# Two graph layers with norms: GpSimd's second subtraction of h waits for the mixed K instead of the second pair of norm factors

### Which function is being tuned?

```python
x = layernorm(x + L0(x, adj, bias))          # L0: top-k similarity graph over the 512 nodes
# second layer, h = x, for each item b
z_l = h @ W_lang.T;  z_g = h @ W_grav.T;  v = h @ W_V.T
A_l = relu(cosine(z_l, z_l)) * not_eye
A_g = exp(-d2(z_g, z_g) / (2 * sigma**2)) * not_eye
K = w_l * rows_to_one(A_l * causal) + (1 - w_l) * rows_to_one(A_g * causal)
x = layernorm(h + (K @ v) @ W_O.T)
```

### Which lines change?

The wait ahead of GpSimd's subtraction for item 1 names another semaphore. Item 0's wait and those inside `low_h` stay, and the subtractions of items 2 and 3 follow in order behind that of item 1.

```diff
                     if b == 0:
                         pool.wait_ge(s["cl_ready"], g + 1)
                     elif b == 1:
-                        pool.wait_ge(s["ln1_ready"], g * 2 + 4)
+                        pool.wait_ge(s["k_ready"], g + 1)
                     low_h(g + 1, 1 - slot, b)
```

### What does the profiler show before the change?

How to read it: one execution, slowest core, us unless ns; L and a number is a source line. 1 busy time by engine, 2 the same in 40 slices (tenths; PEclk the granted TensorE clock), 3 DMA queues, 4 the chain that set the end, 5 groups by cost and what they waited for, 6 DMA issues and landing times.

```text
span 924.2 us, 18552 instructions
## 1 busy us (share of the span) xinstructions
PE 896.2 (97%) x6706; PEld 534.8 (58%) x6706; DVE 751.5 (81%) x1681; ACT 573.9 (62%) x1069; POOL 317.2 (34%) x306
## 2 busy tenths in 40 slices
PE   8999999999999999999999999999999999999995
PEld 6777886565555555555565655555655555555452
DVE  5887488868888888888888888888888888888867
ACT  6987676696565565656656565656565757472623
POOL 4888263054232323232323232324241424240300
PEclk9999999999999999999999999999999999999998
DMA  7553221101423232333332323232323332331311
GB/s 307 197 185 140 86 93 32 62 1 35 81 81 82 71 88 77 82 80 79 80 80 79 95 63 87 72 92 69 108 59 114 52 107 60 100 58 58 58 46 46
DMA packets 105113, 79.55 MB, mean 86 GB/s; under 512 B 81904, under 2 KB 82032, under 8 KB 103152
## 3 DMA queue, kind: packets, MB, share of 16 engines
q1 hardware_dynamic: 105072, 79.02, 31.1%
HBM read 42.80 MB, written 16.81 MB: 64 GB/s over the span
## 4 chain that ended last, share of the span: by engine, by line
PE 34%; DVE 20%; issue 9%; DMA 9%; ACT 8%; POOL 3%; SPq 2%; DVEq 0%; ACTq 0%; POOLq 0%
PE bank L261 7%; PE bank L263 7%; PE bank L262 7%; DMA arena<-in_x 4%; PE pair L261 4%; PE pair L263 4%; PE pair L262 4%; DMA arena<-rn_dram 2%; DVE arena L1783 2%; POOL arena L442 2%; DMA arena<-arena 2%; DVE stats L1726 2%; SPq L333 2%; DVE arena L1773 1%; ACT arena L1213 1%
## 5 line engine op out<-in xcount | busy, mean ns | idle before, releaser
L261 PE MATMUL bank<-arena 128*128 128x512 f16 (+2 forms) x1056 | 290.9, 300 | 8.6 <-DMA arena<-arena 6.9
L262 PE MATMUL bank<-arena 128*128 128x512 f16 (+2 forms) x1056 | 291.5, 300 | 0.0
L263 PE MATMUL bank<-arena 128*128 128x512 f16 (+2 forms) x1056 | 291.4, 300 | 0.0
L438 POOL TENSOR_TENSOR arena<-arena 128x512 f32<-128x512 f32 x60 | 76.2, 1271 | 226.6 <-ACT arena L1090 226.6
L261 PE MATMUL pair<-arena 128*128 128x512 f16 (+1 forms) x400 | 150.4, 376 | 0.0
L262 PE MATMUL pair<-arena 128*128 128x512 f16 (+1 forms) x400 | 150.4, 376 | 0.0
L263 PE MATMUL pair<-arena 128*128 128x512 f16 (+1 forms) x400 | 150.3, 376 | 0.0
L261 PEld LDWEIGHTS bank<-arena 128*128 128x128 f16 x1056 | 103.2, 98 | 74.5 <-DMA arena<-arena 10.8
L263 PEld LDWEIGHTS bank<-arena 128*128 128x128 f16 x1056 | 103.3, 98 | 62.9
L262 PEld LDWEIGHTS bank<-arena 128*128 128x128 f16 x1056 | 103.3, 98 | 57.3 <-issue 0.7
L452 POOL TENSOR_TENSOR arena<-arena 128x512 f16<-128x512 f32 x56 | 64.9, 1160 | 159.9 <-ACT arena L1075 159.9
(11 more groups left out here) (368 smaller groups left out, 1938.6 us busy)
## 6 DMA issues: line engine op xcount, KB each, us to landing
arena<-in_x SPq DMA_DIRECT2D x32, 1024.0 KB, 5.5
out_dram<-arena SPq DMA_DIRECT2D x15, 1024.0 KB, 4.3
arena<-rn_dram SPq DMA_DIRECT2D x15, 256.0 KB, 4.0
arena<-arena SPq DMA_TRANSPOSE x74, 3.2
arena<-in_x SPq DMA_DIRECT2D x2, 512.0 KB, 4.5
arena<-in_w_grav_t SPq DMA_DIRECT2D x1, 1024.0 KB, 7.7
arena<-in_w_lang_t SPq DMA_DIRECT2D x1, 1024.0 KB, 5.4
arena<-in_w_v SPq DMA_DIRECT2D x1, 1024.0 KB, 8.3
```

The lines of the kernel that those rows point to most:

```text
L261: pe.matmul(dst, ah, bh, start=start, stop=False)
L262: pe.matmul(dst, ah, bl, start=False, stop=False)
L263: return pe.matmul(dst, al, bh, start=False, stop=stop)
L438: pool.tensor_tensor(y[:, b, :], y[:, b, :], xg[slot][:, b, :], ALU.add).then_inc(s["y_ready"], 1)
```

### How long did it take before?

| what | value |
|---|---|
| median of 3 runs | 924.71 us (924.14 to 924.78) |
| profiled execution | 925.97 us, span 924.2 us |
| TensorE busy | 896.2 us (97%) |
| VectorE busy | 751.5 us (81%) |
| ScalarE busy | 573.9 us (62%) |
| GpSimd busy | 317.2 us (34%) |
| GpSimd L442, `low_h`, 128x512, 59 times | mean 1172 ns |
| VectorE L1886, one quarter of `k_mix`, 128x128, 60 times | mean 810 ns |
| VectorE L1892, low part of K, 128x512, 14 times | median 692 ns |

### What did the forecast say?

The prediction took TensorE, busy for 97% of the span, to bound the kernel. Six waits shrinking by 0.6 to 4.3 us in all, likeliest 2.7 us, gave 922.0 us, with a range of 919.8 to 924.8 us.

### Did it help?

The kernel needs nearly the same time, 0.44% less.

The changed kernel takes 919.74 us (median of 6 runs, 918.77 to 921.57), against 924.75 us for six runs of the kernel before. The ratio is 0.9956, with a 95% interval of 0.9943 to 0.9968, which is 3.0 to 5.3 us less. The two profiled executions differ by a little more: 919.98 us (span 918.2 us) against 925.97 us (span 924.2 us).

The account below looks back on a forecast made before the run.

Parts of the forecast that it names:

- the mixing is held up by about 1.85 us: VectorE's mixing of K takes 3.00 us beside two GpSimd subtractions, against about 1.15 us with no GpSimd work near.
- ScalarE would split K (round it to its f16 high part) 1.4 us earlier: ScalarE, idle 1.41 us for K, splits K 1.4 us earlier; last norm and last subtraction move up by up to 1.4 us.
- K's transpose would gain at most 0.75 us: In the transpose queue, item 1's transpose holds on until about 461.25, so K's gains at most 0.75 us on 461.99.
- K's low part, 0.69 us on VectorE, would be held up: Beside the third subtraction; if held up like the mixing, it ends only 0.1 to 0.2 us earlier than before.
- TensorE waits only for the transposes of h: Where the change acts, TensorE waits only for these, in six bodies, 6.9 us in all, at most 1.7 us each.
- Its sum over the six listed waits: Each of TensorE's six waits shrinks by 0.1 to 0.75 us: 0.6 to 4.3 us in all, likeliest 2.7 us.
- the bodies without a listed wait would gain nothing: In bodies without a wait, the tail from norm to transpose ends just as TensorE's own work does, so no gain.

### Why was the prediction right in direction and too small in size?

The main cause of the gain is that the transpose of K is issued about 0.7 us earlier against TensorE's work, because GpSimd no longer holds up VectorE's mixing of K. What stands behind it in the SyncE queue, two transposes of h and the load of a later group's x, is issued 0.6 us earlier too. Two runs show it from both sides. With the mixing kept short but ScalarE's split of K held back until GpSimd's third subtraction, K's transpose was issued 0.55 us later than before, and the kernel took 932.09 us against 924.53. With the waits of the kernel before and GpSimd's second and third subtractions cut to 8 of 512 columns, it took 918.24 us.

Where the time went can be estimated from the starts of TensorE's matmuls. From the first mixing to the end the profiled kernel took 698.6 us before and 692.8 us after. Of these 5.8 us about 4.2 came off the pauses ahead of the products with K and with h, and about 1.0 off the pauses at the rounding of z, the second layer's products of h, which wait for the load of x by way of ScalarE and VectorE.

- The prediction said that the mixing is held up by about 1.85 us and would take about 1.15 us. It held: 3.00 us became 1.14 us in each body, and the 60 instructions went from a mean of 810 ns to 343 to 353 ns each. The Trainium skill, "SBUF — State Buffer", section "Who interferes with whom", says that a VectorE instruction with two SBUF inputs contends with a GpSimd instruction that reads SBUF. The trace agrees: the mixing reads two tiles of SBUF, and it stretched from 1.14 to 3.00 us beside two subtractions and to 2.04 us beside one.

- It said that ScalarE would split K (round it to its f16 high part) 1.4 us earlier, and that K's transpose would gain at most 0.75 us because item 1's transpose of h comes first in the queue. Both held: 1.5 us and 0.7 us, measured from the start of the mixing.

- It allowed that K's low part, 0.69 us on VectorE, would be held up by the subtraction beside it. That did not come: in the 14 bodies it took 742 to 751 ns. It was GpSimd that yielded, with a third subtraction of 1.61 us instead of 1.16 us in the body looked at, and no transpose waited for that one: the queue was busy with K's until after it had ended.

- It said that TensorE waits only for the transposes of h. That was a misreading. Four of the six listed waits (1.5, 0.5, 1.7 and 1.1 us) come ahead of the products with K, twelve matmuls before the next body; only 0.8 and 1.3 us are for h. The wait list names only the memory that both transposes share. Both sit in the same queue, one behind the other, so the sum did not suffer by it.

- Its sum over the six listed waits came out, partly by luck. They fell from 6.9 to 4.2 us, the 2.7 us that it held likeliest. But each was to shrink by 0.1 to 0.75 us, and they shrank by 0.03 us (the last, from 1.27 to 1.24) to 1.12 us (the one of 1.1 us went as a whole).

- The step that failed in size is that the bodies without a listed wait would gain nothing. The time fell by 5.0 us (3.0 to 5.3 us), nearly twice the 2.7 us, and the 919.74 us measured lie just under the lower end, 919.8 us, of the range. From the mixing of body 3 to that of body 6, with no listed wait for a transpose in either trace, 136.97 us became 135.57 us. Those bodies had run 0.3 to 0.7 us above 45.19 us, the pace that TensorE then kept. Of the 1.40 us about 0.27 lay in two pauses ahead of the products with h, each under the drawn end of a matmul and so in no list (one is the 0.12 us between 467.64 and 467.98, where matmuls otherwise start 0.22 us apart). About 0.98 us lay in three pauses at the rounding of z. The longest, 0.58 us, follows on an idle time of 1.03 us in which ScalarE waited for the load of x, and after the change both are gone. The prediction did not count that load, which stands behind the transposes in their queue.

- The reason why the gain stops where it does, as an estimate from the traces: K's transpose takes about 3.3 us from issue until TensorE goes on (511.30 to 514.59 in the run with the split held back until the third subtraction). Before the change it was issued 4.42 us after the mixing starts, so it was there at about 7.7 us, and TensorE asked for it at 7.7 us (465.27 - 457.57). It had next to no slack, so that a delay in a body could reach TensorE. Issued at 3.7 us it has about 0.7 us, which absorbs most of these delays. With the changed kernel's split held back until GpSimd's second subtraction it was issued at 4.07 us, which leaves 0.35 us, and the time was still 920.25 us.

What stays open is what the load of x is worth by itself: its part is read from the traces, and no run moved it alone. The 45.19 us to which the bodies come down were not looked into further.

### What carries over to other kernels?

When a transfer lands just as the engine that sets the pace asks for it, the listed waits can understate what an earlier issue is worth, as here with 2.7 us listed and 5.0 us measured: compare the time from body to body, not only the list of waits. Look also at what stands behind that transfer in its queue, here the load of x, and at who waits for that. Once the transfer had a few tenths of a microsecond to spare, more speed ahead of it gave nothing here: the changed kernel with a mixing of 1.14 us took 919.74 us, and the kernel in which only the third subtraction waits for the mixed K, with a mixing of 2.04 us, took 918.88 us. Before GpSimd work is put beside VectorE work, look in the trace at how long that VectorE instruction takes alone and beside it: here those that read two tiles of SBUF were held up, one that reads one tile and a PSUM bank was not, and a 128x4 instruction with a single input was.

### What did the runs show of the hardware that had not been expected?

The hold-up goes either way, by who started first. In the kernel after, K's low part on VectorE started at 456.73, while GpSimd's second subtraction of that body ran until 456.92 (455.77 + 1.15). It took 0.74 us and ended 0.55 us behind that subtraction, and the third subtraction, next in turn, was the one held up. The subtractions by source line, over that stretch:

```profile
L442 POOL TENSOR_TENSOR arena<-arena x3: 1147/1153/1606, 455.8 to 458.5; 128x512 f16<-128x512 f32 x3
```

The third subtraction of the body was stretched to 1606 ns, by about 0.45 us. In the kernel in which only the third subtraction waits for the mixed K, the same instruction on VectorE started at 501.76, while that subtraction ran from 501.14 to 502.30, and VectorE's took 1.09 us instead of 0.69. It ended at 502.85, again 0.55 us behind the subtraction. The same section of the Trainium skill says that the order of issue decides who is blocked, and both runs agree.

VectorE's low part of v, which reads one operand from a PSUM bank and one from SBUF, took 0.69 us from 455.61 on, beside a subtraction that started at 455.77: nothing was added to it. A tiny instruction with one SBUF input was held up all the same: VectorE's 128x4 lower limit on the row sums took 0.74 us while a GpSimd addition ran, in the kernel before:

```profile
448.73 0.74 DVE L1857 TENSOR_SCALAR cf<-cf 128x4 f32<-128x4 f32 x1
449.51 0.18 DVE L1859 RECIPROCAL cf<-cf 128x4 f32<-128x4 f32 x1
...
448.18 1.27 POOL L438 TENSOR_TENSOR arena<-arena 128x512 f32<-128x512 f32 x1 [1.52 <-ACT arena L1090]
```

It ended at 449.47, with the addition (449.45); the reciprocal of the same size right behind it took 0.18 us. In all 15 bodies of the kernel before it ended 0.02 to 0.03 us behind the addition beside it, after 0.41 to 0.90 us.
